# Eight-core vision tower: the mixture of experts summed expert by expert in two alternating accumulators

### What does this kernel compute?

```python
logits = x.mean(axis=1) @ router_w.T
probs = softmax(logits)
topk_vals, topk_idx = top_k(probs, 2)
topk_vals = topk_vals / topk_vals.sum(axis=-1, keepdims=True)
ew = einsum('bk,bke->be', topk_vals, pw[topk_idx])      # one weight for each image and expert
ew = where(ew > 1e-6, ew, 0)
g = gelu(einsum('bsd,edf->ebsf', x, W1) + b1)           # 6 experts, 341 hidden rows each
out_e = einsum('ebsf,efd->ebsd', g, W2) + b2
h = h + einsum('be,ebsd->bsd', ew, out_e)
```

### Which lines change?

The chunks are worked through in a new order: the two whole chunks of each of the experts 0, 1, 3, 4 and 5 come first, in pairs, and then the five that straddle and the single whole chunk of expert 2. Each pair of chunks is summed alone, without scaling, in one of the two accumulators, and VectorE adds weight times accumulator to h. The last six chunks are scaled as before and summed together; their addition brings the biases too. So there are six additions for each pair of images, where there was one. Positions 3 to 6 are split by VectorE alone, 14 and 15 scaled and split by VectorE, 10 to 13 scaled by VectorE and split by ScalarE and GpSimd, and the others split by ScalarE and GpSimd. The down products follow the up products by six chunks, not five. All tables of steps are set anew.

```diff
+ALONE = (0, 1, 3, 4, 5)
+ORDER = [c for e in ALONE for c in range(HIDDEN) if CHUNK_EXPERTS[c] == [e]]
+SCALED_FROM = len(ORDER)
+ORDER += [c for c in range(HIDDEN) if c not in ORDER]
+GROUPS = [(i, i + 1) for i in range(0, SCALED_FROM, 2)] + [(SCALED_FROM, HIDDEN - 1)]
+BOTH_DVE = (3, 4, 5, 6, 14, 15)
...
-ROUTES_PE = {(0, 5): (1, 0), (1, 5): (1, 1), (1, 10): (1, 2), (2, 5): (2, 0), (2, 14): (2, 1), (3, 0): (2, 2)}
...
+ROUTES_PE = {(0, 8): (1, 0), (1, 7): (1, 1), (1, 8): (1, 2), (2, 5): (2, 0), (3, 5): (2, 1), (3, 8): (2, 2)}
...
-    UPS, HELD, LEAD = 4, 2 * RING, 5
+    UPS, HELD, LEAD = 4, 2 * RING, 6
...
+    ADDS = {}
+    for j, (_, final) in enumerate(GROUPS):
+        m, i = divmod(final + LEAD + 1, N)
...
-    def down(pe, n, c):
-        if c == 0:
-
-            pe.wait_ge(s.added.sem, s.added.at(n - 2))
-            if n == 0:
+    def down(pe, n, i):
+        j = group_of(i)
+        first, final = GROUPS[j]
+        if i == first:
+
+            pe.wait_ge(s.added.sem, s.added.at(n, (j - 1) * PAIR))
+            if (n, j) == (0, 0):
                 pe.wait_ge(M.log_x.sem, M.log_x.at(S.G - 2))
-            elif n == 1:
+                pe.wait_ge(r.ready.sem, r.ready.at(0))
+                pe.wait_ge(s.w2_low.sem, 2)
+            elif (n, j) == (0, 1):
                 pe.wait_ge(M.log_f.sem, M.log_f.at(S.G - 1))
-        if (n, c) == (0, 0):
-            pe.wait_ge(s.w2_low.sem, 2)
-
-        wait_low(pe, n, c)
-        w = slice(c * D, (c + 1) * D)
-        k = (n * N + c) % HELD
-        three(out_ps[:, n % 2, 0:T], w2h[:, w], w2l[:, w], gh[:, k], gl[:, k], c == 0, c == N - 1)\
+        wait_low(pe, n, i)
+        w = slice(ORDER[i] * D, (ORDER[i] + 1) * D)
+        k = (n * N + i) % HELD
+        three(out_ps[:, j % 2, 0:T], w2h[:, w], w2l[:, w], gh[:, k], gl[:, k], i == first, i == final)\
...
-        if c % 2 == 0:
-            if c:
-                high_act(act, n, c - 1)
-            elif n:
-                high_act(act, n - 1, N - 1)
-        elif c == N // 2 + 1 and n + 1 < S.G:
+        if i and i - 1 not in BOTH_DVE:
+            high_act(act, n, i - 1)
+        if i == N // 2 + 1 and n + 1 < S.G:
             split_x_act(act, n + 1)
 
-    def high_act(act, n, c):
-
-        act.wait_ge(s.scaled.sem, s.scaled.at(n, c // 2 + 1))
-        act.wait_ge(s.down.sem, s.down.at(n, c + 1 - HELD))
-        k = (n * N + c) % HELD
+    def high_act(act, n, i):
+
+        if i >= SCALED_FROM:
+            act.wait_ge(s.scaled.sem, s.scaled.at(n, sum(x not in BOTH_DVE for x in range(SCALED_FROM, i + 1))))
+        else:
+            act.wait_ge(s.gelu.sem, s.gelu.at(n, i + 1))
+        act.wait_ge(s.down.sem, s.down.at(n, i + 1 - HELD))
+        k = (n * N + i) % HELD
         nc.scalar.activation(gh[:, k], g[:, k], ACT.Copy).then_inc(s.high_a.sem, 1)
 
-    def step_pool(pool, n, c):
-        if c % 2 and (n, c) != last:
-            pool.wait_ge(s.high_a.sem, s.high_a.at(n, c // 2 + 1))
-            pool.wait_ge(s.down.sem, s.down.at(n, c + 1 - HELD))
-            nc.gpsimd.tensor_tensor(gl[:, (n * N + c) % HELD], g[:, (n * N + c) % HELD], gh[:, (n * N + c) % HELD],
-                                    ALU.subtract).then_inc(s.low_p.sem, 1)
-        elif c == N // 2 + 2 and n + 1 < S.G:
+    def high_dve(dve, n, i):
+
+        dve.wait_ge(s.gelu.sem, s.gelu.at(n, i + 1))
+        dve.wait_ge(s.down.sem, s.down.at(n, i + 1 - HELD))
+        k = (n * N + i) % HELD
+        nc.vector.tensor_copy(gh[:, k], g[:, k]).then_inc(s.high_d.sem, 1)
+
+    def low(eng, engine, sig, n, i):
+
+        wait_high(eng, n, i)
+        eng.wait_ge(s.down.sem, s.down.at(n, i + 1 - HELD))
+        k = (n * N + i) % HELD
+        engine.tensor_tensor(gl[:, k], g[:, k], gh[:, k], ALU.subtract).then_inc(sig.sem, 1)
+
+    def step_pool(pool, n, i):
+        if i not in BOTH_DVE:
+            low(pool, nc.gpsimd, s.low_p, n, i)
+        if i == N // 2 + 2 and n + 1 < S.G:
             split_x_pool(pool, n + 1)
...
-    def add(dve, n):
-
-        dve.wait_ge(s.down.sem, s.down.at(n))
...
+    def add(dve, n, j):
+
+        dve.wait_ge(s.down.sem, s.down.at(n, GROUPS[j][1] + 1))
+        if j == 0:
+            dve.wait_ge(M.s.hn.sem, M.s.hn.at(n))
+        else:
+            dve.wait_ge(s.added.sem, s.added.at(n, j * PAIR))
         for b in range(PAIR):
             h = S.h[:, n * T + b * L:n * T + (b + 1) * L]
-            nc.vector.scalar_tensor_tensor(out=h, in0=out_ps[:, n % 2, b * L:(b + 1) * L],
-                                           scalar=S.eb[:, n * PAIR + b:n * PAIR + b + 1], in1=h, op0=ALU.add,
-                                           op1=ALU.add).then_inc(s.added.sem, 1)
-
-    def weight(n, c, b):
-
-        ew = S.em[:, MIXED.index(c)] if c in MIXED else S.ew[:, CHUNK_EXPERTS[c][0]]
-        return ew[:, n * PAIR + b:n * PAIR + b + 1]
-
-    def step_dve(dve, n, c):
-
-        dve.wait_ge(s.gelu.sem, s.gelu.at(n, c + 1))
-        of = lambda ap, c, b: ap[:, (n * N + c) % HELD, b * L:(b + 1) * L]
-        if c % 2 == 0:
-            dve.wait_ge(s.down.sem, s.down.at(n, c + 1 - HELD))
-            for b in range(PAIR):
-                ins = nc.vector.tensor_scalar(of(gh, c, b), of(g, c, b), weight(n, c, b), None, ALU.mult)
-            ins.then_inc(s.high_d.sem, 1)
-        else:
-            for b in range(PAIR):
-                ins = nc.vector.tensor_scalar(of(g, c, b), of(g, c, b), weight(n, c, b), None, ALU.mult)
-            ins.then_inc(s.scaled.sem, 1)
-            dve.wait_ge(s.high_d.sem, s.high_d.at(n, c // 2 + 1))
-            for b in range(PAIR):
-                ins = nc.vector.scalar_tensor_tensor(out=of(gl, c - 1, b), in0=of(g, c - 1, b),
-                                                     scalar=weight(n, c - 1, b), in1=of(gh, c - 1, b),
-                                                     op0=ALU.mult, op1=ALU.subtract)
-            ins.then_inc(s.low_d.sem, 1)
-        if (n, c) == last:
-            k = (n * N + c) % HELD
-            dve.wait_ge(s.down.sem, s.down.at(n, c + 1 - HELD))
-            dve.wait_ge(s.scaled.sem, s.scaled.at(n))
-            nc.vector.tensor_copy(gh[:, k], g[:, k]).then_inc(s.high_d.sem, 1)
-            dve.wait_ge(s.high_d.sem, s.high_d.at(n) + 1)
-            nc.vector.tensor_tensor(gl[:, k], g[:, k], gh[:, k], ALU.subtract).then_inc(s.low_d.sem, 1)
-        if c == LEAD + 1 and n:
-            add(dve, n - 1)
+            out = out_ps[:, j % 2, b * L:(b + 1) * L]
+            if j < len(ALONE):
+                ins = nc.vector.scalar_tensor_tensor(out=h, in0=out, scalar=weight(n, ORDER[GROUPS[j][0]], b), in1=h,
+                                                     op0=ALU.mult, op1=ALU.add)
+            else:
+                ins = nc.vector.scalar_tensor_tensor(out=h, in0=out, scalar=S.eb[:, n * PAIR + b:n * PAIR + b + 1],
+                                                     in1=h, op0=ALU.add, op1=ALU.add)
+            ins.then_inc(s.added.sem, 1)
+
+    def scale(dve, n, i):
+
+        dve.wait_ge(s.gelu.sem, s.gelu.at(n, i + 1))
+        if i in BOTH_DVE:
+            dve.wait_ge(s.down.sem, s.down.at(n, i + 1 - HELD))
+        to, sig = (gh, s.high_d) if i in BOTH_DVE else (g, s.scaled)
+        for b in range(PAIR):
+            ins = nc.vector.tensor_scalar(of(to, n, i, b), of(g, n, i, b), weight(n, ORDER[i], b), None, ALU.mult)
+        ins.then_inc(sig.sem, 1)
+
+    def low_scaled(dve, n, i):
+
+        wait_high(dve, n, i)
+        for b in range(PAIR):
+            ins = nc.vector.scalar_tensor_tensor(out=of(gl, n, i, b), in0=of(g, n, i, b),
+                                                 scalar=weight(n, ORDER[i], b), in1=of(gh, n, i, b), op0=ALU.mult,
+                                                 op1=ALU.subtract)
+        ins.then_inc(s.low_d.sem, 1)
+
+    def step_dve(dve, n, i):
+
+        for m, j in ADDS.get(i, ()):
+            if n - m >= 0:
+                add(dve, n - m, j)
+        if i >= SCALED_FROM:
+            scale(dve, n, i)
+            if i in BOTH_DVE:
+                low_scaled(dve, n, i)
+        elif i in BOTH_DVE:
+            high_dve(dve, n, i)
+            low(dve, nc.vector, s.low_d, n, i)
 
     def end_dve(dve):
-        add(dve, S.G - 1)
+        for i in range(N):
+            for m, j in ADDS.get(i, ()):
+                if m:
+                    add(dve, S.G - 1, j)
```

More of the change, by code:

```diff
@@ new lines @@
+ROUTES_DVE = {(0, 7): (1, 0), (0, 14): (1, 1), (1, 1): (1, 2), (1, 2): (1, 3), (1, 3): (1, 4), (1, 5): (1, 5),
+              (1, 7): (1, 6), (1, 14): (1, 7), (2, 0): (1, 8), (2, 4): (2, 0), (2, 8): (2, 1), (2, 10): (2, 2),
+              (3, 1): (2, 3), (3, 2): (2, 4), (3, 4): (2, 5), (3, 7): (2, 6), (3, 8): (2, 7), (3, 10): (2, 8)}
+TAIL_PE = {(0, 6): "project", (0, 7): "var_b", (0, 14): "up", (1, 2): "up_more", (1, 3): "down", (1, 5): "var_ff",
+           (2, 0): "center", (2, 1): "var_x"}
@@ new lines @@
+TAIL_ACT = {(0, 6): "squares_b", (0, 7): "root_b", (1, 0): "gelus", (1, 2): "squares_ff", (1, 6): "root_ff",
```

(101 more changed lines are left out.)

### What does the profiler show before the change?

The page is one execution under the profiler, slowest core; times in us unless marked ns, Lnnn a source line. Parts: engine busy times, 40 slices in busy tenths (PEclk is TensorE's granted clock), DMA queues, the critical chain, the costliest instruction groups (busy, mean ns, idle before and its releaser), DMA issues. The chain is left out here.

```text
span 684.4 us, 7064 instructions; the slowest of 8 cores (667.5 to 684.4 us)
## 1 busy us (share of the span) xinstructions
PE 555.8 (81%) x2071; PEld 332.6 (49%) x2071; DVE 517.2 (76%) x683; ACT 419.4 (61%) x725; POOL 384.0 (56%) x269
## 2 busy tenths in 40 slices
PE   2960988979999799889689969967577889989845
PEld 1530544535554354445345425433244779779743
DVE  1116799898878767988987899988988768889412
ACT  2374675687577746746767856865545786647503
POOL 2706579489753966684596597396435334334001
PEclk9995899998887788788999999999999997868866
DMA  8326052132405101500610610620004910000031
GB/s 233 114 75 186 1 134 77 51 109 82 125 1 143 48 0 60 127 4 5 139 47 1 144 47 1 143 62 0 1 0 129 322 41 0 1 0 2 1 93 47
DMA packets 13412, 47.96 MB, mean 70 GB/s; under 512 B 1638, under 2 KB 5547, under 8 KB 12478
## 3 DMA queue, kind: packets, MB, share of 16 engines
q1 hardware_dynamic: 12238, 46.73, 24.3%
q10 hardware_dynamic: 1136, 0.79, 0.4%
HBM read 45.46 MB, written 2.06 MB: 69 GB/s over the span
## 5 line engine op out<-in xcount | busy, mean ns | idle before, releaser
L1728 POOL TENSOR_TENSOR mb_rings<-scan 128x788 f32<-128x788 f32 x128 | 228.3, 1802 | 55.0 <-DVE mb_rings L1812 54.2
L1413 PE MATMUL mb_ps<-mb_rings,ident 128*128 128x394 f32 x512 | 219.0, 555 | 1.3 <-DVE mb_rings L1823 1.3
L1812 DVE TENSOR_TENSOR_SCAN mb_rings<-mb_ps,mb_rings 128x788 f32<-128x788 f32 x106 | 190.0, 1792 | 22.6 <-POOL mb_rings L1728 11.3
L1560 ACT ACTIVATE mb_ps<-scan,neg_a 128x394 f32<-128x394 f32 x212 | 117.0, 584 | 105.9 <-DVE mb_rings L1812 88.9
L1823 DVE TENSOR_TENSOR mb_rings<-mb_rings,mb_ps 128x788 f32<-128x788 f32 x128 | 122.0, 953 | 26.2 <-PE mb_ps L1401 13.5
L1413 PEld LDWEIGHTS mb_ps<-mb_rings,ident 128*128 128x128 f32 x512 | 107.3, 214 | 64.1 <-issue 39.8
L1401 PE MATMUL mb_ps<-mb_bc,sel 96*128 96x394 bf16 x128 | 46.7, 365 | 75.5 <-DVE mb_rings L1823 64.6
L1401 PEld LDWEIGHTS mb_ps<-mb_bc,sel 96*128 96x128 bf16 x128 | 12.8, 100 | 129.1 <-DVE mb_rings L1823 101.7
L1215 POOL TENSOR_TENSOR ex_gl<-mb_rings,ex_gh 128x394 fp32r<-128x394 f32 x31 | 35.3, 1137 | 61.3 <-ACT ex_gh L1209 61.3
L1812 DVE TENSOR_TENSOR_SCAN mb_rings<-scan,mb_rings 128x788 f32<-128x788 f32 x22 | 49.4, 2244 | 0.4 <-POOL mb_rings L1728 0.4
L1194 ACT ACTIVATE mb_rings<-mb_ps,cols 128x394 f32<-128x394 f32 x64 | 36.2, 585 | 15.4 <-PE mb_ps L1144 15.2
(11 more groups left out here) (297 smaller groups left out, 1046.7 us busy)
## 6 DMA issues: line engine op xcount, KB each, us to landing
scan<-b_rows SPq DMA_DIRECT2D x32, 788.0 KB, 6.2
scan<-in_modes_w SPq DMA_DIRECT2D x4, 2048.0 KB
tk_pix<-in_pixels SPq DMA_DIRECT2D x2, 1176.0 KB, 10.4
late_pix<-in_pixels SPq DMA_DIRECT2D x2, 1176.0 KB, 5.3
mw<-in_moe_w SPq DMA_DIRECT2D x2, 1024.0 KB
tk_taps<-in_taps SPq DMA_DIRECT2D x1, 1024.0 KB
out<-fi_res SPq DMA_DIRECT2D x4, 197.0 KB, 3.1
by_mode<-mx_rows SPq DMA_DIRECT2D x2, 256.0 KB, 2.7
```

The source lines that it names most:

```text
L1413: mm = nc.tensor.matmul(y_ps[:, half, 0:T], S.ident[:], hc[:, k % RING, half], start=False, stop=(k == NS - 1))
L1560: return nc.scalar.activation(out, dt[:, d, half], ACT.Exp, scale=S.neg_a[:, d, half, k:k + 1])
L1728: nc.gpsimd.tensor_tensor(db[:, k % RING], dtx[:, d], bs[:, k].unsqueeze(1).to_broadcast([P, 2, T]), ALU.mult).then_inc(s.db.sem, 1)
L1812: nc.vector.tensor_tensor_scan(hst[:, k % RING].rearrange("q h t -> q (h t)"), decays.place(S, (n, d, k)), db[:, k % RING].rearrange("q h ...
```

### What were the times without the change?

| | us |
|---|---|
| time of the kernel, median of 2 runs | 687.27 (687.23 to 687.31) |
| the profiled execution, its own time | 686.45 |
| its span on the slowest core (5) | 684.4 |
| spans of the eight cores | 668.7, 668.9, 683.5, 683.7, 684.2, 684.4, 667.5, 669.0 |
| first and last gelu of the mixture, core 5 | 523.0, 631.3 |
| the same on core 0 | 513.2, 620.9 |
| granted TensorE clock, mean, core 5 and core 0 | 0.870, 0.918 |

### What was expected?

TensorE was taken to bound the slowest core's mixture, busy 99.66 of 109 us, capping the gain at 9.3 us of idle time; two thirds, 6 us, gave 687.3 - 6 = 681 us, range 673 to 688.

### Faster or slower?

Run time went down by 2.3%.

The changed kernel took 672.37 us (median of 11 runs) against 687.27; the ratio is 0.977, with a 95% interval of 0.970 to 0.984, so it is faster, but whether by over 2% is not settled. In a later call, beside the kernel before on one chip, it took 662.8 against 672.9 us, ratio 0.986 (0.980 to 0.991). The ratios, and the times in the experiments, leave out executions that took over 1.5% more than the fastest of their kernel, or in which one die ran over 1% longer at a lower clock. The profiled execution took 671.76 us, and its slowest core (0) spans 670.0.

A forecast was written before the change was run, and what follows sets the result against it.

The forecast's parts named there:

- two thirds: Mixture on the slowest core: share of TensorE's 9.3 us idle time taken as the gain, 6 us.
- VectorE limits a core that keeps its clock: Last 28 us of the mixture, core 0 at clock 1.00: VectorE busy 24.98 us, TensorE idle 4 us.
- TensorE limits the core that sets the time, so its idle time caps the gain: Mixture, slowest core: TensorE busy 99.66 of 109 us at clock 0.85, so the gain is at most 9.3 us.
- None of it in the last 28 us: End of the mixture, slowest core: TensorE has no idle time at clock 0.76, so no gain lies there.
- VectorE goes from 84 to 67 us: VectorE's work in the mixture, from counts, mean lengths and an estimate: 67 us against 84, some 17 us less.
- the operations that scale only: VectorE's work in the mixture after the change: 16 chunks scaled only, 32 x 0.351 = 11 us.
- The rival, a lower clock under denser matmuls,: Mixture: TensorE granted 0.76 throughout, stage ends 4 to 5 us later, kernel 692 us; slower by over 2% given 0.05.

### Why was the prediction wrong?

The prediction was 681 us, range 673 to 688: VectorE loses 17 us of work in the mixture, but on the slowest core at most TensorE's 9.3 us of idle time can be won, of which two thirds, 6 us, were taken, and nothing anywhere else. It came out at 672.4 us.

**The main cause.** The mixture's stage, from the first to the last gelu, became 9 to 10 us shorter: it took 107.6 to 108.4 us on the eight cores before and 96.8 to 98.9 after, and on the slowest cores 108.3 and 98.6. Of the 14.4 us by which the span of the slowest core fell, 9.7 lie in this stage, 4.1 behind it and 0.6 ahead of it. It takes two parts of the change together. VectorE's work fell from 91.5 to 82.2 us, and the routing, normalization and spectral steps were placed anew. With the new grouping and the old places the stage took 110.8 us. With the new places (but for the routing of the last pair) and the old scaling all around, it took 104.9 us on six cores and 110.2 on two, and the kernel was no faster (674.4 against 672.9 us). Both together gave 98.6. The new order of chunks, the longer lead and the share that GpSimd took over came with the new grouping and were not tried apart.

**"VectorE limits a core that keeps its clock": right in the main.** The old kernel with 40 of its scalings left out ran the stage in 101.5 us instead of 107.7. With the same 40 operations done on a constant beside it, VectorE at 90.05 us again, it took 106.5. So 8.1 us of VectorE's work were worth 5.0 us of stage, and it was not the only limit.

**"TensorE limits the core that sets the time, so its idle time caps the gain": wrong, and this is the step that failed.** TensorE's busy time at a clock of 0.85 was taken as fixed work of the stage. Two cores of the kernel before show that it did not set the stage's length. On the slowest core TensorE is busy for all of the stage's last 28 us, with 126 matmuls at a mean clock of 0.76. The last 28 us of core 0, whose clock was higher, read:

```profile
594.00:622.00 28.00, 25.95 (x130) 22.70 (x128) 26.58 (x78) 16.47 (x35) 11.71 (x10) 0.95 0.00 1
```

Yet the last pair of images took 21.6 us on the slowest core and 21.7 on core 0, and the whole stage 108.3 us at a mean clock of 0.85 and 107.7 at 0.95. The higher clock bought 0.6 us, so TensorE, though without idle time at the end, was not what set the stage on either core. The Trainium skill, Perfetto Trace Analysis, section Identifying the Most-Contended Engine, warns that busy matmul time is no good measure of how near TensorE is to its limit; the 28.00 us agree. The same section of the Trainium skill goes by the matmul work done against the peak and by the weight loads' busy share instead. Here the weight loads in the last 28 us, 26.21 us on the slowest core and 22.70 on core 0, rose with the lower clock as the matmuls did.

After the change the slowest core ran the stage at a clock of 0.97. There TensorE is busy for 90.39 us in 99.00, so 8.6 us of idle time are still left: the gain of 9.7 us was not drawn from the idle time. The two thirds of it that were taken were a guess, 6 us for a measured 9.7.

What the changed stage takes at a clock of 0.85 stands in no trace. By an estimate from TensorE's 99 us of busy time there before, it could hardly be under 99 us, so on such a core the cap may still hold. The spans point the same way: cores with a mean clock of 0.855 to 0.875 span 681.2 to 686.9 us with the kernel before (18 cores) and 675.4 to 676.4 with the changed one (6 cores). By the medians that is 7.4 us less, against 9.9 on cores above 0.915.

**"None of it in the last 28 us": right in the number, by luck.** By the starts of the gelus the four pairs took 27.5, 29.6, 29.7 and 21.6 us before and 25.7, 22.2, 26.7 and 24.1 after, on the slowest cores. Most came in the second pair, 7.4 us. The last is 2.5 us longer; the routing of pair 3 and more of the spectral steps are placed there now. It grew as much at a higher clock, where TensorE had idle time: 21.7 us before on core 0, 24.1 after on core 2. So TensorE's full end is not the reason.

**"VectorE goes from 84 to 67 us": half the size.** The 84 multiplied counts by mean lengths; the operations overlap, and the busy time of the same lines is 76. After the change the lines of the mixture add up to some 68 us, but the 67 met that by luck: the operations that scale only were put at 11 us and were busy for 18.4, and the other groups came out lower. So VectorE lost 9 us and not 17.

**The rest of the 15 us: clock.** On the slowest cores the stretch after the last gelu fell from 53.1 us at a clock of 0.73 to 49.0 at 0.89. On cores with a mean clock above 0.915 in the same executions it took 46.7 to 49.0 us before and 47.0 to 48.4 after, so these 4 us are not the change's work. Measured again on one chip, such cores span 669.0 us before and 659.1 after, and the kernels took 672.9 and 662.8. The base of 687.27 held a toll of the clock that the prediction counted as the kernel's: in that call none of ten executions of the kernel before took less than 685.0 us, while in the later calls those without a core below a mean clock of 0.91 took 671.7 to 675.2.

**The rival, a lower clock under denser matmuls,** did not come in the profiled execution: the stage's clock was 0.97 on the slowest core after, 0.85 before. In three other executions of the changed kernel cores had a mean clock of 0.86 to 0.87 and spanned some 676 us, so that it keeps the clock up is not shown.

**What was not foreseen** is that two accumulators in turn tie TensorE to VectorE every two chunks. The additions now cause 8.0 us of TensorE's waiting (core 2); with the old places, those waits and one for the routing's sums came to 15.5 us. The new places leave one long wait, here on core 0. The addition (L1282) stands behind ten small routing steps, and the next down product behind the addition:

```profile
568.48 0.73 DVE L1097 TENSOR_SCALAR em<-ew,cols 128x2 f32<-128x2 f32 x5
569.25 1.51 DVE L1101 SCALAR_TENSOR_TENSOR em<-ew,cols,em 128x2 f32<-128x2 f32 x5
570.80 0.75 DVE L1282 SCALAR_TENSOR_TENSOR h<-mb_conv_ps,ew,h 128x197 f32<-128x197 f32 x2
```

```profile
571.60 0.70 PE L1176 MATMUL mb_conv_ps<-ex_gh,mb_w2h 128*128 128x394 f32 x1 [3.13 <-DVE h L1282]
```

With 24 operations added on VectorE, 6.1 us of busy time, the changed kernel's stage grew by 2.5 us on five cores and by some 4 on three.

### What carries over to other kernels?

If a stage lasts equally long on a core at a high clock and on one at a lower clock, TensorE is not its limit, however busy it looks on the slower one, and its idle time there is no cap on a gain at the higher clock. Add up busy times of lines, not counts times means. When a change makes an engine hand a buffer back often instead of seldom, look at what stands ahead of that operation in its queue: here the places of the small steps decided between 110.8 and 98.6 us.

### What did the runs show of the hardware?

TensorE's granted clock can stand between its two levels of 1.2 and 2.4 GHz (0.50 and 1.00) for long. The slowest core before fell to 0.81 in the middle of busy matmuls and, but for short drops to the lower level, was there to the end of the stage:

```profile
572.00:576.00 4.00, 4.00 (x23) 3.72 (x22) 3.18 (x11) 3.86 (x7) 1.52 (x2) 1.00 0.00 0
576.00:580.00 4.00, 4.00 (x21) 4.00 (x21) 3.35 (x13) 3.93 (x7) 1.32 (x2) 0.81 0.00 0
...
608.00:612.00 4.00, 4.00 (x16) 3.98 (x16) 3.30 (x14) 2.06 (x5) 1.04 (x1) 0.56 0.00 0
...
616.00:620.00 4.00, 4.00 (x21) 4.00 (x20) 3.86 (x13) 2.75 (x6) 1.15 (x1) 0.81 0.00 0
```

Read in half microseconds from 615 to 631 us it is 0.81 throughout, so no mix of the two levels. The Trainium skill, TensorE: Matmul & The Clock Gate, section Seeing it yourself, names a current limiter that grants 13/16, which is 0.81, to a whole die. The level agrees. The extent does not: cores 2 and 3 had a clock of 0.76 in 604 to 632 us, while cores 0 and 1 of the same die had 1.00. In that execution the cores fell in pairs, 2 with 3 and 4 with 5, and their spans are some 15 us longer.

A drop to the lower level went with a longer stage in the changed kernel. During TensorE's wait of 3.13 us shown above core 0 fell to 0.50 and was still there when its matmuls went on; core 4, with the same wait of 3.16 us, kept 1.00. The first line is core 0, the second core 4:

```profile
572.00:574.00 2.00, 2.00 (x6) 1.42 (x5) 1.93 (x8) 0.17 (x1) 0.00 (x0) 0.50 0.00 0
572.00:574.00 2.00, 1.82 (x8) 1.54 (x9) 1.93 (x8) 1.05 (x2) 0.00 (x0) 1.00 0.00 0
```

The third pair of images took 26.7 us on core 0 and 24.9 on core 4. That the drop is the cause was not tried apart.
